# Attention probabilities and quantised blocks transposed by DMA instead of TensorE

**Profile.** The page is one execution under the profiler, slowest core; times in us unless marked ns, Lnnn a source line. Parts: engine busy times, 40 slices in busy tenths (PEclk is TensorE's granted clock), DMA queues, the critical chain, the costliest instruction groups (busy, mean ns, idle before and its releaser), DMA issues.

```text
span 1753.0 us, 23191 instructions; the slowest of 8 cores (1742.7 to 1753.0 us)
## 1 busy us (share of the span) xinstructions
PE 1634.8 (93%) x8220; PEld 780.7 (45%) x8352; DVE 775.0 (44%) x1558; ACT 366.0 (21%) x649; POOL 101.7 (6%) x61
## 2 busy tenths in 40 slices
PE   7989999999998999999759999999999899999983
PEld 3434444444444444455323444444444444454531
DVE  4432222211255666656664222221134566675674
ACT  4433132211102111121322222221110221112111
POOL 0000000000101010010121000000010110101011
PEclk9999999999999999999888999999999999999996
DMA  8598565723302111213352646561430211112111
GB/s 247 139 275 222 162 186 161 182 96 120 121 13 73 36 62 47 73 68 112 98 142 89 167 125 174 168 180 64 143 107 1 73 40 69 54 56 73 37 49 48
DMA packets 125297, 190.79 MB, mean 109 GB/s; under 512 B 72832, under 2 KB 72832, under 8 KB 125184
## 3 DMA queue, kind: packets, MB, share of 16 engines
q1 hardware_dynamic: 125184, 189.30, 35.9%
HBM read 130.55 MB, written 41.94 MB: 98 GB/s over the span
## 4 chain that ended last, share of the span: by engine, by line
PE 79%; DVE 7%; DMA 5%; issue 4%; ACT 3%; POOL 1%; DVEq 0%; ACTq 0%; SPq 0%; POOLq 0%
PE ps L626 6%; PE ps L643 6%; PE ps L627 6%; PE ps L628 6%; PE ps L644 6%; PE ps L642 6%; PE ps L692 5%; PE ps L662 5%; PE ps L693 5%; PE ps L661 5%; PE ps L660 5%; PE ps L691 5%; PE ps L712 4%; DMA xc<-x 2%; POOL xc L583 1%
## 5 line engine op out<-in xcount | busy, mean ns | idle before, releaser
L692 PE MATMUL ps<-vl,ptb 128*128 128x512 bf16 x530 | 205.0, 387 | 18.9 <-DVE ptb L1018 17.7
L662 PE MATMUL ps<-kgh,qb 128*128 128x512 bf16 (+3 forms) x634 | 216.9, 347 | 0.6
L661 PE MATMUL ps<-kgl,qb 128*128 128x512 bf16 (+3 forms) x628 | 214.7, 346 | 0.7
L660 PE MATMUL ps<-kgh,qb 128*128 128x512 bf16 (+3 forms) x626 | 213.9, 346 | 0.3
L691 PE MATMUL ps<-vh,ptb 128*128 128x512 bf16 x516 | 200.0, 388 | 14.4 <-DVE ptb L1018 14.1
L693 PE MATMUL ps<-vh,ptb 128*128 128x512 bf16 x538 | 208.0, 387 | 0.7
L643 PE MATMUL ps<-wvs,lt 128*128 128x512 bf16 x441 | 167.1, 379 | 0.7
L644 PE MATMUL ps<-wvs,lt 128*128 128x512 bf16 x441 | 167.1, 379 | 0.4
L642 PE MATMUL ps<-wvs,lt 128*128 128x512 bf16 x434 | 164.5, 379 | 0.4
L967 DVE TENSOR_TENSOR kgl<-ps,kgh 128x512 bf16<-128x512 f32 x64 | 44.3, 692 | 250.9 <-ACT kgh L818 250.9
L712 PE MATMUL ps<-wfb,qt 128*128 128x512 bf16 x499 | 122.9, 396 | 18.9 <-DVE qt L1084 16.0
(11 more groups left out here) (129 smaller groups left out, 2169.2 us busy)
## 6 DMA issues: line engine op xcount, KB each, us to landing
wvs<-wv_s SPq DMA_DIRECT2D x128, 256.0 KB, 3.0
hs<-h_s SPq DMA_DIRECT2D x40, 512.0 KB, 3.6
qb<-q_s SPq DMA_DIRECT2D x32, 512.0 KB, 4.5
xc<-x SPq DMA_DIRECT2D x32, 512.0 KB, 3.7
out<-xc SPq DMA_DIRECT2D x32, 512.0 KB, 2.6
xin<-x SPq DMA_DIRECT2D x28, 512.0 KB, 5.3
q_s<-lt SPq DMA_DIRECT2D x28, 512.0 KB, 3.8
wst<-wq SPq DMA_DIRECT2D x8, 512.0 KB, 5.1
```

The costliest lines, as they stand in the source:

```text
L660: T.matmul(ps[:, 0:w], q[:, 0, j], kgh[:, r], start=(j == 0), stop=False)
L661: T.matmul(ps[:, 0:w], q[:, 0, j], kgl[:, r], start=False, stop=False)
L662: t = T.matmul(ps[:, 0:w], q[:, 1, j], kgh[:, r], start=False, stop=(j == EC - 1 and k + 1 < len(ws)))
L692: T.matmul(ps, pb[:, 0, m], vl[:, o], start=False, stop=False)
```

**Old kernel.**

| | before |
|---|---|
| time, median of 3 runs (lowest) | 1755.96 us (1751.69) |
| the profiled execution: its time, its span | 1754.81 us, 1753.0 us |
| busy TensorE, VectorE, ScalarE, GpSimd | 1634.8, 775.0, 366.0, 101.7 us |
| granted TensorE clock, mean of the span, over the cores | 0.971 to 0.979 |
| TensorE waited for VectorE's copies of the transposed probabilities | 17.7 us at L692, 14.1 us at L691 |
| TensorE waited for qn and for qt | 17.5 us at L702, 16.0 us at L712 |
| TensorE busy from 465 to 825 us, and from 1355 to 1732 us | 345.95 of 360 us, 346.26 of 377 us |

**Computes.**

```python
x = L0_attn_x                                    # (16, 2048, 1024) f32
def _L0_attn_ref(x, WQ, WK, WV):                 # x is layer-normed
    q, k, v = x @ WQ.T, x @ WK.T, x @ WV.T
    scores = einsum('bsk,btk->bst', q, k) * 1024 ** -0.5
    masked = where(tril(scores) == 0, -inf, scores)
    return softmax(masked) @ v
def _L0_ffn_ref(x, w_int8, weight_scale, bias):  # x is layer-normed
    x_norm = x * rsqrt(mean(x * x) + 1e-6)
    scale = 127 / clip(absmax(x_norm), 1e-5)
    x_q = clip(round(x_norm * scale), -128, 127) / scale   # per row
    return x_q @ (w_int8 * weight_scale).T + bias
x = x + layernorm(_L0_attn_ref(layernorm(x), ...))
x = x + layernorm(_L0_ffn_ref(layernorm(x), ...))
```

**Change tried.** The probabilities of a tile are kept by halves of up to eight key blocks; a half's high and low parts lie side by side in one of two buffers pp, and one DMA transpose brings them into one of three buffers pt, from which TensorE reads. The quantised block goes from qn to qt by a DMA transpose too. The two PSUM banks that held transposes become a second pair of banks for the attend, so that tiles take the pairs by turns. There is one buffer for the rows of scores instead of two. The loads of the residual and the stores of the output are issued by GpSimd. The order of the tiles and the order of VectorE's and ScalarE's work in a step are new; a step's scores run in one piece and both halves of the dense product come last.

```diff
 def tile_order(nt):
 
 
-    tail = [nt // 2 - 3, nt // 2 - 2, nt // 2 - 1]
-    rest = [q for q in range(nt) if q not in tail and q != nt // 2]
-    out = [nt // 2]
-    while rest:
-        out.append(rest.pop())
-        if rest:
-            out.append(rest.pop(0))
-    return out + tail
+
+    assert nt == 16
+    return [8, 15, 1, 14, 3, 13, 0, 12, 4, 11, 2, 10, 9, 5, 6, 7]
...
 
-    PS = [nc.alloc_psum_tensor(f"ps{i}", [128, 512], F32).ap() for i in range(6)]
-    TP = [nc.alloc_psum_tensor(f"tp{i}", [128, E], BF16).ap() for i in range(2)]
-    HP = PS + [tp.bitcast(F32) for tp in TP]
...
         qb = [a2(f"qb{i}", [128, 2, EC, 128]) for i in range(2)]
-        ph, pl = a2("ph", [128, 2048]), a2("pl", [128, 2048])
-        row = [a2(f"row{i}", [128, 2048], F32) for i in range(2)]
-        ptb = [a2(f"ptb{i}", [128, 2, 4, 128]) for i in range(2)]
+        pp = [a2(f"pp{i}", [128, 2048]) for i in range(2)]
+        row = a2("row", [128, 2048], F32)
...
@@ -196,18 +192,24 @@
         nk = 128 * (TAU[i] + 1)
         return [min(512, nk - k) for k in range(0, nk, 512)]
 
-    def blocks(i):
+    def halves(i):
 
         nb = TAU[i] + 1
-        return [list(range(b, min(b + 4, nb))) for b in range(0, nb, 4)]
+        return [list(range(b, min(b + 8, nb))) for b in range(0, nb, 8)]
+
+
+    half_no, half_of, pp_before, pp_last, pp_end = {}, [], {}, [None, None], {}
+    for s in range(NSEQ):
+        for i in range(NCH):
+            for h in range(len(halves(i))):
+                u = len(half_of)
+                half_no[s, i, h] = u
+                half_of.append((s, i, h))
+                pp_before[u], pp_last[h] = pp_last[h], u
+        pp_end[s] = tuple(pp_last)
 
     def n_pieces(i):
         return len(pieces(i)) if i < NCH else 0
-
-    def ff_late(i):
-
-
-        return 0 <= i < NCH - 2 and n_pieces(i + 3) < 2
 
 
     NORM_AT = {7: 0, 9: 1, 11: 2, 13: 3}
...
+                for k in range(n_pieces(i + 1)):
                     yield ("SC", s, i + 1, k), 0
-                if K == 1:
-                    yield ("SC", s, i + 1, 0), 0
                 if 0 <= i < NCH:
-                    for p in range(len(blocks(i)[:2])):
-                        yield ("PT", s, i, p), 6
-                if K > 1:
-                    yield ("SC", s, i + 1, K - 1), 0
-                if ff_late(i - 2):
-                    yield ("FF", s, i - 2, 1), 5
-                if 0 <= i < NCH:
-                    yield ("AV", s, i, 0), 2
-                    yield ("AV", s, i, 1), 3
-                    for p in range(2, len(blocks(i))):
-                        yield ("PT", s, i, p), 6
+                    yield ("AV", s, i, 0), 6 if i % 2 else 2
+                    yield ("AV", s, i, 1), 7 if i % 2 else 3
+                if nxt and i == NCH:
+                    yield ("KG", s + 1, 0, 2), 0
                 if i >= 1:
-                    yield ("QT", s, i - 1), 6
-                    if nxt and i == NCH:
-                        yield ("KG", s + 1, 0, 2), 0
                     yield ("FF", s, i - 1, 0), 4
-                if i >= 1 and not ff_late(i - 1):
                     yield ("FF", s, i - 1, 1), 5
                 if nxt and i == NCH - 1:
                     yield ("KG", s + 1, 0, 0), 0
                     yield ("KG", s + 1, 0, 1), 0
 
     bank, before = {}, {}
-    count, last = [0] * 8, {"kg": 1, "tp": 1}
+    count, last = [0] * 8, {"kg": 1}
     for key, b in fills():
...
@@ -315,6 +300,22 @@
             wait_lt(eng, s, g, c - 1)
         elif g and not up(s, g - 1):
             wait_lt(eng, s, g - 1, 3)
+
+    def wait_pt(eng, u):
+
+        eng.wait_ge(pt_in[u % 3], 16 * (u // 3 + 1))
+
+    def wait_attended(eng, u):
+
+        s, i, h = half_of[u]
+        if h + 1 == len(halves(i)):
+            wait_full(eng, "AV", s, i, 1)
+        else:
+            eng.wait_ge(p_half, u_first(u))
+
+    def u_first(u):
+
+        return sum(h + 1 < len(halves(i)) for _, i, h in half_of[:u + 1])
 
 
...
@@ -400,12 +401,25 @@
                     SY.wait_ge(lt_out[k], 16 * (s + 1) * NCH // 2)
             ld(qb[i % 2].rearrange("p a j t -> p (a j t)"), q_d[s * NCH + TAU[i]], q_in[i % 2])
 
-        def load_xr(s, i):
-            if i >= 2:
-                SY.wait_ge(o_out[i % 2], 16 * ((s * NCH + i) // 2))
-            else:
-                wait_full(SY, "KG", s, NG - 1, EC - 1)
-            ld(xc[i % 2], x_d[s, TAU[i] * 128:(TAU[i] + 1) * 128, :], xr_in[i % 2])
+        def transpose_p(s, i):
+
+            for h, bs in enumerate(halves(i)):
+                u = half_no[s, i, h]
+                w = 128 * len(bs)
+                SY.wait_ge(v_pl, u + 1)
+                if u >= 3:
+                    wait_attended(SY, u - 3)
+                SY.dma_start_transpose(
+                    out=pt[u % 3][:, 0:2 * w].rearrange("p (b t) -> p b t", t=128),
+                    in_=pp[h][:, 0:2 * w]).then_inc(pt_in[u % 3], 16)
+
+        def transpose_q(s, i):
+
+            SY.wait_ge(v_q, s * NCH + i + 1)
+            if i:
+                wait_full(SY, "FF", s, i - 1, 1)
+            SY.dma_start_transpose(out=qt.rearrange("p (j t) -> p j t", j=EC),
+                                   in_=qn).then_inc(qt_in, 16)
 
 
         for d in range(EC):
...
-                        spill(s + 1, 0, 1)
-                        transpose(s + 1, 0, 2)
-                    if i == NCH:
-                        transpose(s + 1, 0, 3)
-                        spill(s + 1, 0, 2)
-                        load_x(s + 1, 1, 0)
-                        load_x(s + 1, 1, 1)
-                    if i == NCH + 1:
-                        spill(s + 1, 0, 3)
-                if i >= 2:
-                    t = s * NCH + i - 2
-                    SY.wait_ge(g_o, t + 1)
-                    ld(out_d[s, TAU[i - 2] * 128:(TAU[i - 2] + 1) * 128, :], xc[i % 2],
-                       o_out[i % 2])
-                    if i < NCH:
-                        load_xr(s, i)
-        for b in range(2):
-            SY.wait_ge(o_out[b], 16 * NSEQ * NCH // 2)
+
+                if nxt and NCH - 4 <= i < NCH:
+                    load_h_up(i - NCH + 4)
+                if nxt and i == NCH - 3:
+                    load_x(s + 1, 0, 0)
+                    load_x(s + 1, 0, 1)
+                if nxt and i == NCH - 2:
+                    transpose(s + 1, 0, 1)
+                    load_x(s + 1, 0, 3)
+                if nxt and i == NCH - 1:
+                    spill(s + 1, 0, 0)
+                    spill(s + 1, 0, 1)
+                    transpose(s + 1, 0, 3)
+                    spill(s + 1, 0, 2)
+                if n_pieces(i + 1) > 1:
+                    if i:
+                        transpose_q(s, i - 1)
+                    transpose_p(s, i + 1)
+                else:
+                    if i + 1 < NCH:
+                        transpose_p(s, i + 1)
+                    if i:
+                        transpose_q(s, i - 1)
+                if nxt and i == NCH - 3:
+                    transpose(s + 1, 0, 0)
+                    load_x(s + 1, 0, 2)
+                if nxt and i == NCH - 2:
+                    transpose(s + 1, 0, 2)
+                if nxt and i == NCH - 1:
+                    load_x(s + 1, 1, 0)
+                    load_x(s + 1, 1, 1)
+                    spill(s + 1, 0, 3)
 
 
     def pool():
...
@@ -565,7 +580,14 @@
         then(G.memset(maskn, 0.0))
         G.affine_select(out=maskn, in_=maskn, compare_op=ALU.is_ge, fill=MASKED,
                         base=0, pattern=[[-1, 128]], channel_multiplier=1).then_inc(g_init, 1)
+        def load_xr(s, i):
+            G.dma_start(out=xc[i % 2], in_=x_d[s, TAU[i] * 128:(TAU[i] + 1) * 128, :]
+                        ).then_inc(xr_in[i % 2], 16)
+
         for s in range(NSEQ):
+            wait_full(G, "KG", s, NG - 1, EC - 1)
+            load_xr(s, 0)
+            load_xr(s, 1)
             for j in range(EC):
                 G.wait_ge(wf_ld[j % 2], 16 * (s * EC // 2 + j // 2 + 1))
                 G.tensor_copy(wf[:, j * E:(j + 1) * E],
@@ -581,6 +603,12 @@
                                         ALU.subtract).then_inc(g_lo, 1)
                 G.wait_ge(a_z, t + 1)
                 G.tensor_tensor(xc[i % 2], xc[i % 2], yy, ALU.add).then_inc(g_o, 1)
+                G.wait_ge(g_o, t + 1)
+                G.dma_start(out=out_d[s, TAU[i] * 128:(TAU[i] + 1) * 128, :],
+                            in_=xc[i % 2]).then_inc(o_out[i % 2], 16)
+                if i + 2 < NCH:
+                    G.wait_ge(o_out[i % 2], 16 * (t // 2 + 1))
+                    load_xr(s, i + 2)
         SYN = nc.gpsimd
         for b in range(2):
             SYN.wait_ge(o_out[b], 16 * NSEQ * NCH // 2)
...
-        def p_transpose(s, i, p):
-            key = ("PT", s, i, p)
-            if p == 0:
-                T.wait_ge(a_ph, s * NCH + i + 1)
-                T.wait_ge(v_pl, s * NCH + i + 1)
-            wait_empty(T, *key)
-            for a, src in enumerate((ph, pl)):
```

(295 more changed lines are left out.)

29 lines of the change are left out of this document (5 added, 24 removed).

**After the run.** The kernel now needs 1.3% less time.

The kernel after takes 1729.7 us (median of its undisturbed runs) against 1751.7 us of the kernel before, a ratio of 0.9873 (95% interval 0.9858 to 0.9888): 22 us or 1.3% faster. Three of its six runs showed a lower granted clock on one die or both, and one of the six before took 2045.7 us; medians and ratio leave these out.

What follows compares the result with a forecast made beforehand. TensorE bounds most tiles (26.1 us each), the two-buffer residual loop the last (25.0 us). Gains of 31 and 12 us less losses of 15, 5 and 5 us make 18 us less: 1738 us, range 1706 to 1768.

Steps and rivals of the forecast that it cites:

- TensorE's relief: Attention stages: 800 transposes of 57 ns leave TensorE, 1.4 us a tile; some 22 TensorE-bound tiles gain 31 us.
- The residual loop gets 1.5 us longer: GpSimd-issued store and load 1 us more each, VectorE 0.5 us less; 10 tiles lose 15 us, middle ones 5 us.
- Most of the transfers are hidden, only the end pays: Transfers of about 5.3 us mostly hidden; at the very end the quantised block's is exposed, about 4 us; end loses 5 us.
- the time ahead of an attend: Next tile's score and usually a dense product, an estimated 10 us or more, hide most of the 5.3 us transfers.
- The waits for the copies come back: Of TensorE's 31.8 us waiting for transposes' copies, 12 us are recovered; part only hid the residual loop.
- the sum of 18 us less: Whole kernel: gains of 31 and 12 us, losses of 15, 5 and 5 us, giving 1738 us.
- the slower outcome: Store and load through GpSimd cost 3 us more per tile; 28 us loop binds every tile, about 1785 us; slower 0.08.

**Why the prediction came out near, and which step of it failed.**

The main cause of the 22 us (1751.7 to 1729.7 us, ratio 0.9873, 0.9858 to 0.9888) is that TensorE lost 800 transposes of 57 ns in stretches where it sets the pace. From a sequence's first score to the eleventh of its 16 dense products, both sequences together and on the mean of the cores, the kernel became 35.4 us shorter (706.9 to 671.5 us): 596 of the transposes stood there, 34 us, and TensorE's idle time stayed nearly as it was (23.8 to 22.1 us). In the last five tiles of the sequences 10.2 us of that were lost again (275.4 to 285.6 us): the other 204 transposes, 12 us, went, but TensorE waited 22.7 us more (53.1 to 75.8 us).

*TensorE's relief: about 22 middle tiles gain 1.4 us each, 31 us.* Borne out: the 34 us above. With the transposes done twice in the kernel before, TensorE had 45 us more to do and the kernel took 31 us more (ratio 1.0177, 1.0146 to 1.0209); up to the eleventh dense products it was 21.0 us more for 34 us of work, as work put in fills idle time first (23.8 to 14.6 us). So the 34 us count in full only because the kernel after waits there as long as the kernel before, for other things.

*The residual loop gets 1.5 us longer, 15 us in some 10 last tiles and 5 us in middle ones.* The loop is GpSimd's add, the store, the load of the next residual into the same buffer and VectorE's and ScalarE's work on it, up to the next add. The cause was right, the price in the last tiles too high. With GpSimd's queue put into the kernel before alone, store and load took 7.9 us from the end of the add instead of 6.3, the last four turns of the loop in sequence 2 took 103.8 us from add to add instead of 97.6 (mean of the eight cores; 1.6 us each), and the kernel took 1776.1 us, 24 us more (1.0136, 1.0116 to 1.0157). In the kernel after, store and load take 8.4 us in these turns and 9.6 us in the ten turns of the sequence before them, where transposes run beside them; but the four turns took 100.8 us, 0.8 us more each (1.3 us on the slowest core), as the rest of a turn became 1.2 us shorter and not 0.5 us. In sequence 2 the chain of waits goes through the loop in nearly every tile from the fifth on, and still the loop costs little in the middle: with the result stored from yy, so that the load no longer waits for the store, the kernel after became 18 us faster (1712.0 us, ratio 0.9786, 0.9724 to 0.9848), 2.8 us of it by the profile ahead of the eleventh dense products and 17.1 us behind them. The kernel before became 13 us faster with that (1738.5 us, ratio 0.9925, 0.9907 to 0.9942).

*Most of the transfers are hidden, only the end pays, 5 us.* Right in the place: of the 62.5 us that TensorE waits for the quantised block 53.1 us lie behind the eleventh dense products, and so do the 19.9 us that it waits for VectorE to take up a dense product (yy). The loop and the end together were to lose 20 us; 10.2 us were measured. The last two steps of sequence 2 took 6.6 us more (from 24.2 + 19.1 to 25.6 + 24.3 us between dense products), but 3.3 us of that come with GpSimd's queue alone (25.8 + 20.8 us with it in the kernel before). In the middle the transfer is hidden, though thinly: with the quantised block's transfer done twice the kernel after became 43 to 51 us slower, of which its profile shows 30.9 us ahead of the eleventh dense products. One of the two waits of the middle shows how little is left, and that the forecast looked at the time ahead of an attend and not at the place of the quantisation in VectorE's order. VectorE's timeline of the kernel after (start us, length us; in brackets the idle time before and what ended it):

```profile
1511.53 0.16 DVE L1030 TENSOR_TENSOR stc<-stc 128x1 f32<-128x1 f32 x1 [0.79 <-ACT stc L785]
1516.50 1.41 DVE L1034 SCALAR_TENSOR_TENSOR xc<-ps,stc,xc 128x512 f32<-128x512 f32 x2 [4.81 <-DMA xc<-x]
...
1520.92 1.40 DVE L1078 SCALAR_TENSOR_TENSOR yy<-ps,stc,bias_bc 128x512 f32<-128x512 f32 x2
...
1529.97 0.69 DVE L1069 TENSOR_SCALAR qn<-dd 128x1024 bf16<-128x1024 f32 x1
```

and TensorE's timeline behind it:

```profile
1529.57 0.38 PE L712 MATMUL ps<-vh,pt 128*128 128x512 bf16 x1
1534.17 3.36 PE L724 MATMUL ps<-wfb,qt 128*128 128x512 bf16 x9 [4.23 <-DMA qt<-qn]
```

The residual lands 4.8 us late, VectorE adds it, and as this step has one small score it writes the output of the tile before (yy) ahead of the quantised block, which is ready 0.7 us after TensorE's last attend; then the transfer of 3.13 us is all exposed. So the 4.2 us that the trace puts down to the transfer are here the sum of a late residual, an order and a transfer.

*The waits for the copies come back, 12 us.* This step failed: 2 us came back. TensorE's waits for copied probabilities were 31.8 us and those for transferred ones are 8.9 us, but ahead of the eleventh dense products other waits took their place. On the slowest core of each kernel these are, before, 22 us for the copies and 2 us for the low probabilities; after, 7 us for the transfers of probabilities, 8.4 us for VectorE to read scores out of PSUM and 9.4 us for the quantised block. So the idle time there is 22.1 us, after 23.8 us before the change (mean of six cores). The vanished copies, the single buffer for the rows of scores and the second pair of attend banks all act here; no run put one of them back alone, and which of them made which wait stays open. The new order of the tiles is no part of the gain that could be seen: with the old order put back the kernel after stood at 0.9849 (0.983 to 0.9869).

That the sum of 18 us less, 1738 us, came so near is in part luck: the recovered waits were put 10 us too high and the loss in the last tiles 10 us too high, and the two went opposite ways. The price of the slower outcome, 1785 us, does not follow from its own terms: a loop of 28 us in every tile, against 26.1 us in 22 tiles and 25.0 us in 10, adds 72 us and not 29. Measured were 25.2 us a turn in the last four tiles.

**What to carry to other kernels.**

Work taken off the bounding engine is worth its time only in those tiles that have no other loop as long: compute the loop of every recycled buffer (add, store, load, first use) before and after, and count in it what the same change does to the transfers' queue. A loop that stands on the chain of waits is not yet a cost: if the bounding engine's own work is about as long, shortening the loop gains little, here 2.8 us in two thirds of the tiles. A wait that a page names for one transfer may be the end of a chain that began elsewhere; shorten or double one link at a time, and expect each to move only a part. A TensorE transpose replaced by a DMA needs its source ready some microseconds earlier (here 3.1 and 4.8 us by the medians), so the place of its producer in the vector engine's order has to move with it.

**What the runs showed of the hardware.**

Store and load of 512 KB took longer from GpSimd's queue even with nothing beside them: a store 2.93 us instead of 2.62, with 0.58 us between the end of the add and its start instead of 0.06; the issue itself takes GpSimd 0.58 us and SyncE 0.34 us. The Trainium skill, page "DMA: Bandwidth & Descriptors", section "Anatomy of one DMA — SWDGE (gpsimd) path", gives about 2.0 us plus the bytes at 436 GB/s for such a transfer, by which 512 KB would take an estimated 3.2 us; the trace has 2.93 us for an undisturbed store, 0.3 us less.

The DMA transposes of the probabilities, 4.8 us by the median in the kernel after and 4.3 us with the loop shortened, took 10.30 us there in the tile where a store (1438.23), the load of a residual (1438.81) and the transpose (1438.92) were issued within 0.7 us; the load took 7.29 us. The residual's load has a median of 6.0 us in that kernel, against 3.7 us in the kernel before.

After TensorE had stood idle for 4.2 us, the dense product's 16 matmuls took 5.30 us instead of 3.45. The busy time by stretch of the kernel after shows the granted clock there (PEclk, share of full speed):

```profile
1500.00:1529.00 29.00, 29.00 (x144) 13.78 (x142) 16.90 (x39) 9.13 (x19) 5.79 (x4) 1.00 0.41 93
1530.00:1534.00 4.00, 0.00 (x0) 0.00 (x0) 2.72 (x9) 0.50 (x2) 0.56 (x2) 1.00 0.86 226
1534.00:1540.00 6.00, 5.83 (x20) 2.35 (x21) 1.80 (x5) 0.00 (x0) 0.00 (x0) 0.72 0.44 155
```

It is 0.72 in the 6 us after the gap, so part of them ran at the lower level of 1.2 GHz, and this gap cost some 1.9 us more than its length. Over the 393 us of sequence 2 between the first and the last dense product the mean was 0.95, in the kernel before 0.97.

VectorE's subtraction that gives the low probabilities changed its price by its place. In the kernel before it ran beside GpSimd's add (POOL from 1667.31 to 1669.67):

```profile
1668.10 2.51 DVE L1011 TENSOR_TENSOR pl<-row,ph 128x896 bf16<-128x896 f32 x1 [1.56 <-ACT ph L849]
```

In the kernel after, where it stands ahead of the add, the groups by form (count, busy us, mean ns) have:

```profile
L1008 DVE TENSOR_TENSOR pp<-row,pp 128x896 bf16<-128x896 f32 x4 | 4.3, 1080 | 1.8 <-ACT pp L847 1.8
```

2.51 us against 1.08 for the same 896 columns. The Trainium skill, page "SBUF — State Buffer", section "SBUF: two separate sides", says that VectorE with two SBUF inputs and GpSimd share a pair of ports of which one holds the other off for a whole instruction; the two rows agree with that: a subtraction of 1.08 us that begins when the add ends would end at 1669.67 + 1.08 = 1670.75 us, and it ended at 1670.61.
